# Twelve small tables: one-hots in pairs, two samples innermost, the twelfth table gathered for three blocks

### What does this kernel compute?

```python
# 512 samples, 27 tables of 128 columns: eight of 1,000 rows, ten of 1,250, the others larger
e = jnp.stack([tbl_0[ids[:, 0]], ..., tbl_26[ids[:, 26]]], axis=1)
dot = jnp.einsum('bnd,bmd->bnm', e, e)
z = dot.reshape(512, 27 * 27)[:, [i * 27 + j for j in range(1, 27) for i in range(j)]]
h = jnp.concatenate([z, dense_ctx], axis=1)          # 351 products and 16 dense values
h = jnp.maximum(h @ W_top1 + b_top1, 0.0)            # 367 x 512
h = jnp.maximum(h @ W_top2 + b_top2, 0.0)            # 512 x 256
y = h @ W_top3                                       # 256 x 1
```

### What was edited?

One-hots are made two chunks at a time: the ids are held twice, the second copy less one (written by VectorE), and one instruction writes two neighbouring one-hots. ScalarE makes the last two of every table, where it made one or two before. `et` holds the samples in pairs, two neighbours side by side for each table, and the order of the samples follows. `z` lies in the freed buffers of the tables, so the dense input is loaded later. The twelfth table is looked up for block 3 alone and gathered for blocks 0 to 2, and block 3 takes six groups of diagonal products instead of five.

```diff
-COLS = [slice(0, BATCH)] * (NS - 1) + [slice(P, BATCH)]
+COLS = [slice(0, BATCH)] * (NS - 1) + [slice(3 * P, BATCH)]
...
-BYACT = [1, 2] * (NS // 2)
-ACT_HOTS = [sum(BYACT[:t]) for t in range(NS)]
-DVE_HOTS = [sum(CHUNKS[:t]) - ACT_HOTS[t] for t in range(NS)]
+PAIRS_DONE = [sum(CHUNKS[:t]) // 2 - t for t in range(NS)]
 LO = 2
-LOS = [[(a, min(a + LO, CHUNKS[t])) for a in range(0, CHUNKS[t], LO)] for t in range(NS)]
-LOS_DONE = [sum(len(los) for los in LOS[:t]) for t in range(NS)]
-LOWAT = [[min(a + 1, CHUNKS[t] - BYACT[t] - 1) for a, _ in LOS[t]] for t in range(NS)]
+LOS_DONE = [sum(CHUNKS[:t]) // LO for t in range(NS)]
 RAWS, SPLITS, HOTS, EBANKS = 4, 3, 16, 3
...
-GATHERED = [NB + 1] + [NB] * 3
+GATHERED = [NB + 1] * 3 + [NB] * 1
...
-AT = [[4 * (g - g % 4) + (g - s) % 4 * 4 + s for g in range(LANES)] for s in range(QUADS)]
+AT = [[2 * (16 * (g // 8) + (g - s) % 4 * 4 + s) + g // 4 % 2 for g in range(LANES)] for s in range(QUADS)]
 SAMPLE = [s * LANES + g for e in range(P) for s in range(QUADS) for g in range(LANES) if AT[s][g] == e]
-DIAGONALS = 5
+DIAGONALS = 6
...
-        sids = sb("sids", [TP, RAWS, BATCH], I16)
+        sids = sb("sids", [TP, RAWS, 2, BATCH], I16)
...
+        z = raw[:, 1:3, :].rearrange("p t m -> p (t m)")[:, 0:BLOCKS * ZW].rearrange("p (c k) -> p c k", k=ZW)
...
-        et = sb("et", [P, BATCH, PITCH])
-        z = sb("z", [P, BLOCKS, ZW])
+        et = sb("et", [P, BATCH // 2, PITCH, 2])
...
-            return (et[:, c * P:(c + 1) * P, slots[0]:slots[-1] + 1],
-                    emb[USE[c, g] % EBANKS][:, 0:len(slots) * P].rearrange("p (q b) -> p b q", b=P))
+            return (et[:, c * P // 2:(c + 1) * P // 2, slots[0]:slots[-1] + 1, :],
+                    emb[USE[c, g] % EBANKS][:, 0:len(slots) * P].rearrange("p (q b two) -> p b q two", b=P // 2, two=2))
...
-                sp.dma_start(sids[:, t % RAWS, :], small_ids[t, :].partition_broadcast(TP)).then_inc(sids_in[t], 16)
+                sp.dma_start(sids[:, t % RAWS, 0, :], small_ids[t, :].partition_broadcast(TP)).then_inc(sids_in[t], 16)
                 for
...
-                    sp.dma_start(z[:, :, NPAIR:ZW], dense.rearrange("(p c) d -> p c d", c=BLOCKS)).then_inc(dense_in, 16)
...
+            sp.wait_ge(runs_used, RUNS_DONE[LAST - 1])
+            sp.dma_start(z[:, :, NPAIR:ZW], dense.rearrange("(p c) d -> p c d", c=BLOCKS)).then_inc(dense_in, 16)
...
-                nc.scalar.activation(et[:, COLS[t], SLOT[t]], look_up_bank(t), ACT.Copy
+                pairs = slice(COLS[t].start // 2, COLS[t].stop // 2)
+                nc.scalar.activation(et[:, pairs, SLOT[t], :], look_up_bank(t).rearrange("p (b two) -> p b two", two=2),
+                                     ACT.Copy
...
+            def squares(t):
+                act.wait_ge(shifted, t + 1)
+                if t:
+                    act.wait_ge(act_hot_made, t)
+                nc.scalar.activation(square[:, :, 0:WIDTH[t]], sids[:, t % RAWS, :, COLS[t]], ACT.Square,
+                                     bias=negrow[:, KINDS.index(CHUNKS[t]), CHUNKS[t] - 2:CHUNKS[t] - 1]
+                                     ).then_inc(squared, 1)
+
             def one_hots(t):
 
-                act.wait_ge(sids_in[t], 16)
-                for i in range(BYACT[t]):
-                    ch, m = CHUNKS[t] - BYACT[t] + i, ACT_HOTS[t] + i
-                    if m == 0:
-                        act.wait_ge(warmed, 1)
-                    if m >= 2:
-                        act.wait_ge(act_hot_made, m - 1)
-                    nc.scalar.activation(square[:, m % 2, 0:WIDTH[t]], sids[:, t % RAWS, COLS[t]], ACT.Square,
-                                         bias=negrow[:, KINDS.index(CHUNKS[t]), ch:ch + 1]
-                                         ).then_inc(squared, 1)
-                for i in range(BYACT[t]):
-                    n, m = DONE[t] - BYACT[t] + i, ACT_HOTS[t] + i
-                    act.wait_ge(squared, m + 1)
-                    if n >= HOTS:
-                        act.wait_ge(runs_used, RUN_OF[n - HOTS] + 1)
-                    nc.scalar.activation(hot[:, n % HOTS, 0:WIDTH[t]], square[:, m % 2, 0:WIDTH[t]], ACT.Relu,
-                                         bias=1.0, scale=-1.0).then_inc(act_hot_made, 1)
+                n = DONE[t] - 2
+                act.wait_ge(squared, t + 1)
+                if n >= HOTS:
+                    act.wait_ge(runs_used, RUN_OF[n + 1 - HOTS] + 1)
+                nc.scalar.activation(hot[:, n % HOTS:n % HOTS + 2, 0:WIDTH[t]], square[:, :, 0:WIDTH[t]], ACT.Relu,
+                                     bias=1.0, scale=-1.0).then_inc(act_hot_made, 1)
...
+            squares(0)
             one_hots(0)
             for t in range(LAST):
+                squares(t + 1)
                 split_high(t + 1)
                 one_hots(t + 1)
...
-                for ch in range(CHUNKS[t] - BYACT[t]):
-                    for n, (a, b) in enumerate(LOS[t]):
-                        if ch == LOWAT[t][n]:
-                            dve.wait_ge(hi_made, HI_OF[t][a])
-                            nc.vector.tensor_tensor(
-                                lo[:, t % SPLITS, a * D:b * D], raw[:, t % RAWS, a * D:b * D],
-                                hi[:, t % SPLITS, a * D:b * D].bitcast(F32), ALU.subtract).then_inc(lo_made, 1)
-                    n = DONE[t] - CHUNKS[t] + ch
-                    if n >= HOTS:
-                        dve.wait_ge(runs_used, RUN_OF[n - HOTS] + 1)
-                    nc.vector.tensor_scalar(hot[:, n % HOTS, 0:WIDTH[t]], sids[:, t % RAWS, COLS[t]],
-                                            rowid[:, KINDS.index(CHUNKS[t]), ch:ch + 1], None,
-                                            ALU.is_equal).then_inc(hot_made, 1)
+                nc.vector.tensor_scalar(sids[:, t % RAWS, 1, COLS[t]], sids[:, t % RAWS, 0, COLS[t]], 1.0, None,
+                                        ALU.subtract).then_inc(shifted, 1)
+                dve.wait_ge(shifted, t + 1)
+                for ch in range(0, CHUNKS[t], LO):
+                    if ch < CHUNKS[t] - 2:
+                        n = DONE[t] - CHUNKS[t] + ch
+                        if n >= HOTS:
+                            dve.wait_ge(runs_used, RUN_OF[n + 1 - HOTS] + 1)
+                        nc.vector.tensor_scalar(hot[:, n % HOTS:n % HOTS + 2, 0:WIDTH[t]], sids[:, t % RAWS, :, COLS[t]],
+                                                rowid[:, KINDS.index(CHUNKS[t]), ch:ch + 1], None,
+                                                ALU.is_equal).then_inc(hot_made, 1)
+                    dve.wait_ge(hi_made, HI_OF[t][ch])
+                    nc.vector.tensor_tensor(
+                        lo[:, t % SPLITS, ch * D:(ch + LO) * D], raw[:, t % RAWS, ch * D:(ch + LO) * D],
+                        hi[:, t % SPLITS, ch * D:(ch + LO) * D].bitcast(F32), ALU.subtract).then_inc(lo_made, 1)
 
...
-                if c == 1:
+                if c == 3:
                     pe.wait_ge(last_copied, 1)
...
-                        et[:, b:b + QUADS, :].rearrange("p b f -> p (b f)"), et[:, b:b + QUADS, 1:NF],
+                        et[:, b // 2:b // 2 + QUADS, :, b % 2].rearrange("p b f -> p (b f)"),
+                        et[:, b // 2:b // 2 + QUADS, 1:NF, b % 2],
...
-                            et[:, b, 0:ND], et[:, b, 1:NF], start=True, stop=True)
```

More of the change, by code:

```diff
@@ L173, in build @@
         hot_made, act_hot_made, runs_used = sem("hot_made"), sem("act_hot_made"), sem("runs_used")
-        squared, warmed = sem("squared"), sem("warmed")
+        squared, warmed, shifted = sem("squared"), sem("warmed"), sem("shifted")
         emb_full, emb_copied, emb_copied_dve = sem("emb_full"), sem("emb_copied"), sem("emb_copied_dve")
@@ L288, in _ @@
             nc.scalar.activation(square[:, 0, 0:1], negrow[:, 0, 0:1], ACT.Square).then_inc(warmed, 1)
+            act.wait_ge(warmed, 1)
             split_high(0)
+            squares(0)
             one_hots(0)
             for t in range(LAST):
+                squares(t + 1)
                 split_high(t + 1)
@@ L327, in _ @@
             nc.vector.memset(gram[:, :, :], 0.0).then_inc(gram_cleared, 1)
-            nc.vector.memset(et[:, BATCH - P:BATCH, NF:PITCH], 0.0).then_inc(et_cleared, 1)
+            nc.vector.memset(et[:, (BATCH - P) // 2:BATCH // 2, NF:PITCH, :], 0.0).then_inc(et_cleared, 1)
             dve.wait_ge(rows_made, 2 * len(KINDS))
@@ L412, in look_up_run @@
                 for ch in range(a, b):
-                    act_ch = ch - (CHUNKS[t] - BYACT[t])
-                    if act_ch < 0:
-                        pe.wait_ge(hot_made, DVE_HOTS[t] + ch + 1)
+                    if ch < CHUNKS[t] - 2:
+                        pe.wait_ge(hot_made, PAIRS_DONE[t] + ch // 2 + 1)
                     else:
-                        pe.wait_ge(act_hot_made, ACT_HOTS[t] + act_ch + 1)
+                        pe.wait_ge(act_hot_made, t + 1)
                     nc.tensor.matmul(bank, hi[:, t % SPLITS, ch * D:(ch + 1) * D],
```

(2 more changed lines are left out.)

### What does the profiler show before the change?

One profiled execution on the slowest core, in us unless ns is written; L12 is line 12 of the kernel. 1 busy time (PEld: TensorE's weight loads), 2 busy tenths in 40 slices (PEclk: granted clock), 3 DMA queues, 4 the chain that ended last, 5 costly groups with the idle time before them and its releaser, 6 DMA issues.

```text
span 108.1 us, 3434 instructions
## 1 busy us (share of the span) xinstructions
PE 96.2 (89%) x1451; PEld 78.7 (73%) x1451; DVE 66.2 (61%) x174; ACT 62.4 (58%) x102; POOL 69.6 (64%) x73
## 2 busy tenths in 40 slices
PE   0079999999889999999999995999999799898992
PEld 0047678678668887886888884888898689797890
DVE  5098889999979989999999104402630073206302
ACT  5084999997998999999496036122522061503230
POOL 7787777787877778877877777777777760000000
PEclk9999999999999999999999999999999999999999
DMA  1788879998777678850112222121221211000000
GB/s 27 228 245 291 329 171 333 352 352 278 264 109 285 147 251 311 198 197 24 49 30 58 56 62 55 53 56 49 55 71 50 55 49 30 6 6 3 6 0 1
DMA packets 7746, 14.03 MB, mean 130 GB/s; under 512 B 2529, under 2 KB 4833, under 8 KB 7730
## 3 DMA queue, kind: packets, MB, share of 16 engines
q1 hardware_dynamic: 5778, 9.80, 29.0%
q0 software_dynamic: 1952, 4.00, 12.7%
HBM read 13.79 MB, written 0.00 MB: 128 GB/s over the span
## 4 chain that ended last, share of the span: by engine, by line
PE 58%; DMA 11%; DVE 10%; ACT 7%; issue 6%; SPq 6%; ACTq 0%; DVEq 0%
PE gram L463 11%; DMA raw<-in_small 11%; PE hid L490 11%; PE emb L418 8%; PE emb L423 8%; DVE hot L342 5%; PE tail L505 4%; PE emb L434 4%; PE hid L505 3%; DVE lo L336 3%; ACT hi L238 2%; PE emb L477 2%; PE tail L513 2%; PE hid L418 2%; PE hid L423 2%
## 5 line engine op out<-in xcount | busy, mean ns | idle before, releaser
L227 POOL DMA_INDIRECT got<-in_tbl,idx x61 | 67.7, 1110 | 18.5 <-issue 18.5
L342 DVE TENSOR_SCALAR hot<-sids,rowid 128x512 fp32r<-128x512 int16 (+1 forms) x86 | 37.4, 471 | 2.7 <-DMA sids<-in_small_ids 2.7
L418 PE MATMUL emb<-hot,hi 128*128 128x512 f32 x94 | 29.3, 422 | 7.3 <-ACT hi L238 6.2
L418 PEld LDWEIGHTS emb<-hot,hi 128*128 128x128 f32 x94 | 17.8, 198 | 13.6 <-issue 6.1
L423 PE MATMUL emb<-hot,lo 128*128 128x512 f32 x94 | 26.7, 402 | 0.0
L336 DVE TENSOR_TENSOR lo<-raw,hi 128x256 fp32r<-128x256 f32 x52 | 21.1, 415 | 2.9 <-ACT hi L238 2.9
L423 PEld LDWEIGHTS emb<-hot,lo 128*128 128x128 f32 x94 | 18.2, 194 | 3.9
L367 DVE STREAM_TRANSPOSE raw<-gram 128x416 f32<-128x416 f32 x8 | 4.5, 595 | 22.7 <-PE gram L463 22.7
L238 ACT ACTIVATE hi<-raw 128x1024 fp32r<-128x1024 f32 (+3 forms) x14 | 14.2, 1014 | 5.5 <-DMA raw<-in_small 5.5
L278 ACT ACTIVATE square<-hid,b1s 128x128 f32<-128x128 f32 x16 | 5.0, 364 | 17.2 <-PE hid L490 17.2
L463 PE MATMUL gram<-et 128*26 128x26 f32 x984 | 12.9, 191 | 1.9 <-DVE raw L367 1.1
(11 more groups left out here) (34 smaller groups left out, 47.9 us busy)
## 6 DMA issues: line engine op xcount, KB each, us to landing
raw<-in_small SPq DMA_DIRECT2D x7, 512.0 KB, 6.7
raw<-in_small SPq DMA_DIRECT2D x4, 640.0 KB, 6.1
sids<-in_small_ids SPq DMA_DIRECT2D x12, 128.0 KB, 4.8
got<-in_tbl,idx POOLq DMA_INDIRECT x61, 4.5
w1s<-in_w SPq DMA_DIRECT2D x1, 768.0 KB, 7.9
w2s<-in_w SPq DMA_DIRECT2D x1, 512.0 KB, 9.1
raw<-in_small SPq DMA_DIRECT2D x2, 128.0 KB, 3.9
raw<-in_small SPq DMA_DIRECT2D x1, 256.0 KB, 4.1
```

Of the source, the lines that this page charges most:

```text
L227: pool.indirect_dma_start(got[:, sum(GATHERED[:c]) + q, :], None, tables[ORDER[q]][:, :], bass.IndirectOffsetOnAxis(idx[:, c, ORDER[q]:ORD ...
L342: nc.vector.tensor_scalar(hot[:, n % HOTS, 0:WIDTH[t]], sids[:, t % RAWS, COLS[t]], rowid[:, KINDS.index(CHUNKS[t]), ch:ch + 1], None, ALU ...
L418: nc.tensor.matmul(bank, hi[:, t % SPLITS, ch * D:(ch + 1) * D], hot[:, (DONE[t] - CHUNKS[t] + ch) % HOTS, 0:WIDTH[t]], start=(ch == 0), s ...
```

### How long did it take before?

| | |
|---|---|
| median of 3 runs | 109.04 us (109.03 to 109.43) |
| profiled execution, its own time | 109.91 us |
| profiled execution, span | 108.1 us |
| TensorE busy (PE) | 96.2 us, 89% |
| VectorE busy (DVE) | 66.2 us, 61% |
| ScalarE busy (ACT) | 62.4 us, 58% |
| GpSimd busy (POOL) | 69.6 us, 64% |
| gathers (L227) | 61, 67.7 us busy |
| one-hots of VectorE (L342) | 86, 37.4 us busy |
| products of samples (L463) | 984 matmuls, 12.9 us busy |
| granted TensorE clock | full in all slices |

### What was predicted before the run?

VectorE, ScalarE and TensorE share a tight look-up stage to about 58 us; then the gather queue sets the end. 109.04 + 2.5 (gathers) - 0.35 (quicker pace) + 0.2 (sixth diagonal group) = 111.4 us, range 110.0 to 112.9.

### Faster or slower?

The edit cost 10.6% of the run time.

The changed kernel takes 121.32 us (median of 4 executions, 119.62 to 122.42) against 109.24 us for the kernel before (also 4, 109.03 to 111.06): the ratio is 1.106, 95% interval 1.091 to 1.121. The profiled execution took 121.31 us, its span is 119.5 us.

A forecast was written before the change was run, and what follows sets the result against it.

The forecast's parts named there:

- all of that brings TensorE earlier: Look-up stage: paired one-hots, narrower last look-up and shorter et copies bring TensorE earlier to block 3's last transpose, awaiting its gather.
- the look-ups end some 2 us earlier: Look-up stage: ending some 2 us earlier brings the quicker gather pace sooner and gives back about 0.35 us.
- the gather queue already set the end of the kernel before: Block 3's last transpose: idle 0.28 us, began at 92.55 us; last gather issued at 87.95, landing 4.5 us later at 92.45.
- Two more gathers cost 2.5 us: Gather queue: 61 to 63 gathers, both new ones ahead of block 3's, 1.25 us apart; the last lands 2.5 us later.
- A sixth diagonal group: Behind block 3's last transpose: one more group costs 0.27 us and saves under 0.1 of the 2.01 us behind.
- the strided reads of `et` might slow the small matmuls: TensorE: strided reads of et may slow the 216 small matmuls, a risk of ending above 111.4 us.
- VectorE's longer instructions slow it: Look-up stage: VectorE's longer instructions may slow the gathers there, a risk of ending above 111.4 us.
- a less busy VectorE lets it reach the late pace of 1.25 us: Rival, 37 early gathers: late pace gives back 10 us of queue, about 106.5 us; faster by over 0.5% had chance 0.10.

### Why was the prediction wrong?

The forecast was slower, 111.4 us with a range of 110.0 to 112.9. It was slower, by 12.1 us instead of 2.4, for a reason that the forecast didn't have: that the direction came out right was mostly luck.

**The main cause.** The change makes VectorE shift the ids of each table for ScalarE's squares, and has it do so behind all its work on the table before; on ScalarE the squares stand ahead of the high part of the table, for which VectorE's low parts wait. That closes a ring through both engines, 5.3 us a round for a table of 8 chunks. Each engine stood idle some 16 us, and the look-ups ended 9.56 us later. With only the shift moved one table ahead, the changed kernel fell from 121.3 to 112.9 us and that stage from 58.7 to 49.7 us. With only such a ring put into the kernel before, it rose from 110.2 to 124.2 us.

**The step that failed: "all of that brings TensorE earlier" to block 3's last transpose.** The look-ups were judged by the size of their instructions, and those did shrink: VectorE's total fell from 66.2 to 62.2 us, ScalarE's from 62.4 to 59.5, a pair of one-hots takes 757 ns for 2 x 477. The order was not read. The diff shows both halves of the ring, a wait for `shifted` in front of the squares and the squares ahead of the high part. The forecast had the look-ups end some 2 us earlier, worth 0.35 us in the pace of the gathers, and no term for their ending later; they ended 9.56 us later.

Even with the ring open little of the saving shows in that stage, since TensorE was already busy in 48.1 of its 49.2 us. With the shift moved ahead the eleventh table ended 0.5 us later than before (TensorE busy in 48.3 of 49.7 us). With ScalarE's high part put ahead of its squares it ended 1.4 us earlier, and then TensorE waited 7.9 us for gathers.

**The premise that the gather queue already set the end of the kernel before.** It was built on 0.28 us of idle time in front of the transpose of block 3's last group, and on the median of 4.5 us that a gather takes to land. Both were misread. In the changed kernel the last gather starts 11.5 us ahead of that transpose, and 0.32 us of idle time still stand there, put down to issue: it was no wait for data. The median is taken over all gathers, most of them in the crowded first half. The DMA view of the kernel before gives the landing by stretch, here for the gathers issued from 3 to 60 us and for the last one alone (87.9 to 93 us); the last number is the median time from issue to landing:

```profile
got<-in_tbl,idx POOLq DMA_INDIRECT x38, 4.8
```
```profile
got<-in_tbl,idx POOLq DMA_INDIRECT x1, 2.5
```

The last gather, issued at 87.95 us, had landed by 90.45 us, 2.1 us before the transpose began.

**Two more gathers cost 2.5 us.** In the changed kernel they cost nothing, since they end early. With the change of the twelfth table alone they do set the end, and the kernel took 112.23 us against 110.22, a ratio of 1.023: 2.0 us where 2.5 had been counted. That the two sizes are close is in part luck, and some of the 2.0 us can be the clock, which stayed full in all of the profiled execution and not in the other three. The last gather started 3.8 us later (the two themselves at 1.25 us each, the rest a slower pace in the look-ups), less the 2 us in hand, and block 3's last transpose began 1.8 us later. The mechanism was right for this part, and in the whole it was hidden behind the ring.

**The smaller terms.** A sixth diagonal group was priced at 0.27 us and took 0.31. That the strided reads of `et` might slow the small matmuls: 194 ns each after, 191 before, so they don't.

**The pace of the early gathers.** The forecast named two ways in which it might change: VectorE's longer instructions slow it, or a less busy VectorE lets it reach the late pace of 1.25 us, for a kernel of 106.5 us (a time given without its sum). The pace hardly moved, 1.53 us for 1.52, with VectorE busy 72% instead of 95%. But the runs speak for both effects, which nearly cancelled here. With single one-hots and the ring put in, VectorE was busy 75% and the pace was 1.44 us. With pairs and ScalarE's high part put first, VectorE was busy 92% and the pace was 1.69 us (one execution); with pairs and the shift moved ahead, 89% and 1.56 us. A single gather beside single one-hots mostly takes 1.1 to 1.3 us, beside pairs 1.3 to 1.4, and 0.94 in VectorE's pauses. None of the runs came near 1.25 us in that stage. So the pairs seem to cost the gather queue time, and with ScalarE's high part put first it shows: the last gather started at 93.70 us, for 87.95 in the kernel before, and the transpose that needs it waited 1.21 us. "SBUF — State Buffer" of the Trainium skill, in "SBUF: two separate sides", says that while VectorE runs an instruction in a two-port mode, GpSimd can't write the descriptors of its DMAs. The traces agree in direction, with the durations just given; in which mode the one-hots run, no run here shows.

**What is left of the loss** lies behind the look-ups. With the ring open the changed kernel is still 2.5% (1.5 to 3.5) slower than before. TensorE stops for 2.0 us in the midst of block 1's products, and again in the kernel with the shift moved ahead (2.0 us) and in that with only the twelfth table changed (1.65 us). What causes it stays open; the last section has what the traces show of it.

### What carries over to other kernels?

Before adding up shorter instructions, follow each new semaphore around: what an engine issues before it, what the waiting engine has behind it, and whether that leads back to the first within one step of the loop. If it does, the round of the ring is the time of the step, however idle the engines; a producer for the next step belongs ahead of the long work of this one. And a short wait is evidence for a transfer only if the trace names that transfer: the landing time to use is that of its own stretch, not the median of all. Last, a ring that is opened uncovers what it hid: in one of the two kernels with the ring open it was the gather queue.

### What did the runs show of the hardware?

- TensorE's clock fell within the stop of 2.02 us, at 79.0 us, and came back at about 82.4 us. The windows of the kernel after show the granted clock in the third column from the right, 1.00 being 2.4 GHz and 0.50 being 1.2 GHz:

```profile
78.50:79.00 0.50, 0.00 (x0) 0.00 (x0) 0.00 (x0) 0.00 (x0) 0.20 (x2) 1.00 0.00 0
79.00:79.50 0.50, 0.00 (x0) 0.00 (x0) 0.00 (x0) 0.00 (x0) 0.50 (x1) 0.50 0.47 131
```
```profile
77.50:79.50 2.00, 0.03 (x5) 0.00 (x0) 0.51 (x3) 0.00 (x0) 1.63 (x2) 0.88 0.23 66
79.50:80.40 0.90, 0.85 (x49) 0.80 (x49) 0.00 (x0) 0.00 (x0) 0.59 (x2) 0.50 0.01 0
80.40:83.00 2.60, 2.60 (x32) 2.48 (x34) 0.00 (x0) 0.04 (x1) 1.99 (x3) 0.61 0.21 61
83.00:86.00 3.00, 3.00 (x141) 2.70 (x134) 0.00 (x0) 1.22 (x4) 2.39 (x3) 1.00 0.24 67
```
```profile
82.00:82.50 0.50, 0.50 (x5) 0.50 (x4) 0.00 (x0) 0.00 (x0) 0.26 (x1) 0.58 0.06 8
82.50:83.00 0.50, 0.50 (x23) 0.38 (x25) 0.00 (x0) 0.04 (x1) 0.44 (x1) 1.00 0.07 25
```

  Twelve matmuls of layer 1 took 2.58 us there and 1.60 us in the kernel before, so here a stop of 2 us cost 3. In the kernel with only the twelfth table changed, the clock stayed at 1.00 over a stop of 1.65 us at the same place, and the same twelve matmuls took 1.60 us.
- Ahead of that stop, between 76 and 77.5 us, one packet of instructions moved, by the DMA view of that window:

```profile
q8 instruction: 1, 0.02, 4.0%
```

  In the kernel with the shift moved ahead one moved between 68 and 69 us and the stop lasted to 70.56; with only the twelfth table changed, between 66 and 67 us, and the stop lasted to 69.37. The kernel before also moved such packets, without a stop of this length. A later, shorter stop (0.57 to 1.00 us) stands in all six kernels, and its place is fixed in TensorE's instructions and not in time: it comes after 55 matmuls of a run of 64 in the kernel before and in that with the ring put in, 13 us apart, and after 53 of them in the four kernels that have two transposes more ahead of it. That fits a stream of instructions that runs out where the matmuls are short, but no run tested it. "Runtime: NRT & Kernel Launch" of the Trainium skill, in "Instruction fetch mechanics", has the sequencer fetch its instructions in blocks of 16 KiB and calls the cost of a crossing mostly hidden; if these are such crossings, here it wasn't.
- Copying a PSUM bank into `et` took ScalarE 1,129 ns where every sample's value went 128 bytes from the last, and 615 ns with pairs of values side by side: as many elements, 514 ns less. In the changed kernel those eleven copies took 6.8 us for 12.4.
